# Expert blocks reordered, weight halves counted apart, low halves of the weights on VectorE

## The chip, the core and the metric

The kernel runs on one core of one Trainium2 chip. The metric is device microseconds of one execution. Inside a core, TensorE multiplies (and transposes, by a product with the identity), VectorE and ScalarE read its results from eight PSUM banks, GpSimd works between SBUF tensors and issues the indexed DMAs, and SyncE issues the other DMAs. The engines run their own instruction queues and meet through semaphores.

## The reference, cut to what matters

Three blocks follow one another: a cross attention, a self attention, and a mixture of four expert attentions with the two best experts per token. The change is in the third alone:

```python
for e in range(4):
    member = (top2 == e).any(-1)
    order = argsort(~member, stable=True)            # members first
    xg = take(x, order)                              # 4 sequences of 1024 tokens, 512 wide
    q, k, v = xg @ wq[e] + bq[e], xg @ wk[e] + bk[e], xg @ wv[e] + bv[e]   # 16 heads of 32
    att = softmax(where(valid, 0.5 * q @ k.T, -1e9))
    y = (att @ v) @ wo[e] + bo[e]
    out = out.at[order].add(wg * y)
x = x + out
```

As the tensors are reshaped in the kernel's call, a sequence is 32 tokens long for the attention, and each expert's members are packed into rows behind one another.

## The kernel before

The last phase, `moe_phase` (line 1491), runs over 19 *supertiles* of 512 packed rows. Supertile s does the attention of its four tiles of 128 rows, one per *slot* j = 0 to 3, and at the same time the projections k, q, v of supertile s + 1. A body is written for the first supertile, for the next to last (`near`) and for the last; the 16 between run in a hardware loop of two bodies, so that the jump back to the loop's head comes once in two supertiles.

Every product is made in three passes of reduced precision: an operand is split into a high half (ScalarE copies it to the fp32r type) and a low half (the rest, by a subtraction). For weights, `w_hi` (line 2087) makes the high half in two ScalarE instructions of 128x1024, and `w_lo` (line 1788) the low half in one GpSimd subtraction of 128x2048. One weight is made per slot: q in slot 0, the output weight in 1, v in 2, k of the supertile after next in 3. They pass through one raw tile, `w32`: SyncE may load the next weight (`load_w`, line 1654) only when the low half of the last is done.

TensorE's order is written by hand (`slot`, line 2013). A slot holds four products in eight *halves* h0 to h7 (`chunk`; the list `ORDER`, line 1500, says which: k0 k1 k2 o0, k3 q0 q1 o1, q2 q3 v0 o2, v1 v2 v3 o3). Their results go alternately to two banks, `bank_k`, so a product waits until the one before it but one was taken: k, q and v by ScalarE (`take`), o by VectorE's `residual`. Between the halves stand four *turns* (`turn`, line 1958) of the exponents, all into `bank_t`: ScalarE evicts turns 0 and 2 and VectorE 1 and 3 before. Then come the scores of the next slot, the sums over values (`sums`), and the turn of their result (`turn_sums`), both in `bank_o`. In slot 2 the codes of the next supertile are turned too (`turn_codes_last` to `bank_t`, `turn_codes` to `bank_o`), in slot 3 the rows (`turn_rows`, four, by turns in `bank_t` and `bank_o`; ScalarE and VectorE make their high and low halves, `rows_hi`, `rows_lo`).

VectorE's order in a slot before (line 2357): eviction of turns 1 and 3; four shifts of the next scores (`shift`: a maximum and an addition), the normalise of the sums after the second; `output`; the four totals of the exponents; in slot 2 the settings, edges and codes; in slot 3 two low halves of rows; `add_bias` and `residual` of the tile before; in slot 3 two more low halves.

ScalarE's order in a slot before (line 2183): turn 0, the high half of the output before, the next weight (which waits for its DMA), one take, turn 2, a take, four exponents, a take, and in slot 3 the rows. GpSimd's: writing out a tile by an indexed DMA, reading in one, the low half of the output (`output_lo`), the weight's low half.

Of the kernel before, what the change touches and what calls it, by code (L numbers as in the profile page):

```python
# [15 lines left out]
F32 = mybir.dt.float32  # L16
# [1474 lines left out]
def moe_phase(nc, scale, w_d, bias_d, bo_d, comp_d, tab_d, exp_d, v_d, out_d):  # L1491
# [29 lines left out]
    T_META, T_X = 12, (17, 18)  # L1521
    O_META, O_X = 6, (9, 10)

    def at_t(s, k):

        gone = (3 if k > T_META else 2) if isinstance(s, int) and s == LAST else 0
        return 5 + 19 * s + k - gone

    def at_o(s, k):

        gone = (3 if k > O_META else 2) if isinstance(s, int) and s == LAST else 0
        return 5 + 11 * s + k - gone
# [8 lines left out]
    with ExitStack() as ctx:  # L1541
# [108 lines left out]
        def _(sp):  # L1650
# [65 lines left out]
            sp.wait_ge(s_o, 2)  # L1716
            sp.wait_ge(s_t, 2)
# [12 lines left out]
            def body(s, b, next_half, first=False, near=False, last=False):  # L1730
# [25 lines left out]
                if not last:  # L1756
                    if not near:
                        load_w(e2, QQ, split_of(s, KQ))
# [4 lines left out]
                    store_v(s, n, 1)  # L1763
                    load_v(n, 0)
                    store_v(s, n, 2)
# [7 lines left out]
        def _(pool):  # L1773
# [14 lines left out]
            def w_lo(q, m, src):  # L1788

                wait(pool, s_seen, (s_w_hi, q))  # L1790
                nc.gpsimd.tensor_tensor(w[m][1][:], src, w[m][0][:].bitcast(F32), ALU.subtract).then_inc(s_w_split, 1)  # L1791
# [31 lines left out]
            def body(s, b, next_half, first=False, near=False, last=False):  # L1823
                def slot(j):
# [28 lines left out]
        def _(pe):  # L1853
# [21 lines left out]
            def output(s, j, part, at=None):  # L1875

                bank, u = at or use(s, ("o", j))
                if part == 0:
                    need(pe, s_o_split, s * SUP + j)
                    if j == 1:  # L1880
                        need(pe, s_w_split, split_of(s, OQ))
# [19 lines left out]
            def turn_rows(u_t, u_o, n, c):  # L1901
# [3 lines left out]
                bank, s_done, s_free, u = (bank_t, s_t, s_t_free, u_t) if c % 2 == 0 else (bank_o, s_o, s_o_free, u_o)  # L1905
# [84 lines left out]
            for c in range(C):  # L1990
                turn_rows(c // 2, c // 2, 0, c)
            turn_codes_last(2, 0)
            turn_codes(2, 0)
            for n, (what, g) in enumerate(FIRST):
                if g == 0:
                    pe.wait_ge(s_w_split, "kqv".index(what) + 1)
                if n == 0:
                    pe.wait_ge(s_t_free, 2)
                    pe.wait_ge(s_o_free, 2)
                for part in range(2):  # L2000
                    if what == "v":
# [3 lines left out]
            for c in range(C):  # L2005
                turn_rows(3 + c // 2, 3 + c // 2, 1, c)
# [3 lines left out]
            def body(s, b, next_half, first=False, near=False, last=False):  # L2010
                n = s + 1

                def slot(j):
# [49 lines left out]
                    if j == SUP - 1 and not last and not near:  # L2063
                        turn_rows(at_t(s, T_X[0]), None, n + 1, 0)
# [6 lines left out]
                    if j == SUP - 1 and not last and not near:  # L2071
                        turn_rows(None, at_o(s, O_X[0]), n + 1, 1)
                    half(7)
                    if j == SUP - 1 and not last and not near:
                        turn_rows(at_t(s, T_X[1]), None, n + 1, 2)
# [714 lines left out]
```

## Time and profile before

| | us |
|---|---|
| median of 3 runs | 3773.14 (3772.46 to 3774.91) |
| the profiled execution | 3768.62 |
| its span, first to last instruction | 3766.90 |

| engine | busy us | share of the span |
|---|---|---|
| TensorE, matmuls | 3272.9 | 87% |
| VectorE | 1999.6 | 53% |
| ScalarE | 1483.8 | 39% |
| GpSimd | 1085.9 | 29% |

The expert phase begins at about 2104 us of the span and ends with it. Times in timelines are us from the span's start. In a row of a timeline the first number is the start, the second the time taken, and the bracket at the end the engine's idle time ahead and what ended it. TensorE's granted clock is a share of full speed: 1.00 is 2.4 GHz, 0.50 is 1.2 GHz. A matmul's duration overlaps its neighbours', so TensorE's pace is read from starts.

### The profile page before, as it was taken

How to read it: one execution, taken by the hardware profiler on the slowest of the kernel's cores; microseconds unless marked ns; L12 is line 12 of the kernel's file. 1: busy time of each engine (PE TensorE's matmuls, PEld its weight loads, DVE VectorE, ACT ScalarE, POOL GpSimd, SP SyncE). 2: the span in 40 equal slices, each digit the busy share in tenths (PEclk: the TensorE clock that was granted, in tenths of full speed). 3: DMA queues.
4: the chain of work that ended last, by engine and by line, in shares of the span. 5: the costliest groups of instructions: out<-in, count | busy, mean ns of one | idle time of the engine just before them, and what ended most of it. 6: DMA issues, size and time to landing. Idle time of an engine off the chain costs nothing. (4 is left out here: it accounts for less than half of the span.)

```text
span 3766.9 us, 102354 instructions
## 1 busy us (share of the span) xinstructions
PE 3272.9 (87%) x37447; PEld 2558.9 (68%) x37447; DVE 1999.6 (53%) x3904; ACT 1483.8 (39%) x2968; POOL 1085.9 (29%) x859
## 2 busy tenths in 40 slices
PE   8579999999999956999972598888889888898896
PEld 6457777777777745777772477676667667676675
DVE  5135454544544455455451266666656656666575
ACT  3244544544445423333310244343433343343342
POOL 1012222222222211111124433333334333343332
PEclk9789999999999977999965799999999999999998
DMA  4541121221211145122133443343333433444331
GB/s 156 216 145 59 53 61 58 59 60 51 67 57 54 56 166 231 68 82 82 40 107 130 168 134 125 124 153 117 127 118 127 132 131 125 130 129 138 135 113 44
DMA packets 263323, 407.75 MB, mean 108 GB/s; under 512 B 85859, under 2 KB 151524, under 8 KB 248422
## 3 DMA queue, kind: packets, MB, share of 16 engines
q1 hardware_dynamic: 226982, 288.95, 23.9%
q10 hardware_dynamic: 18752, 63.25, 4.4%
q0 software_dynamic: 17280, 51.41, 3.8%
q8 instruction: 197, 3.23, 0.4%
q14 instruction: 112, 0.92, 0.1%
HBM read 288.48 MB, written 121.32 MB: 109 GB/s over the span
## 5 line engine op out<-in xcount | busy, mean ns | idle before, releaser
L1861 PE MATMUL e_bank_k<-e_xt,e_w 128*128 128x512 f32 x1824 | 519.2, 425 | 41.5 <-issue 35.8
L1861 PEld LDWEIGHTS e_bank_k<-e_xt,e_w 128*128 128x128 f32 x1824 | 339.4, 198 | 124.2 <-issue 56.8
L627 PE MATMUL c_bank_k<-c_cth,c_wk 128*128 128x512 f32 x1536 | 415.1, 412 | 0.8 <-DVE c_vend L920 0.8
L627 PE MATMUL c_bank_k<-c_wv,c_cth 128*128 128x512 f32 x1536 | 414.2, 411 | 0.0
L1791 POOL TENSOR_TENSOR e_w<-e_w,e_w 128x2048 fp32r<-128x2048 f32 x74 | 338.2, 4571 | 57.7 <-ACT e_w L2090 57.7
L788 ACT ACTIVATE c_probs<-c_bank_s,c_negmax 128x257 f32<-128x257 f32 x512 | 236.8, 473 | 288.3 <-DVE c_negmax L874 240.4
L1806 POOL DMA_INDIRECT out<-e_y,e_put x76 | 77.9, 1025 | 898.1 <-DVE e_y L2334 886.4
L868 DVE COPY c_v<-c_bank_k 128x512 f32<-128x512 f32 x256 | 177.0, 692 | 292.6 <-PE c_bank_k L627 290.7
L627 PEld LDWEIGHTS c_bank_k<-c_cth,c_wk 128*128 128x128 f32 x1536 | 271.2, 190 | 82.0 <-issue 26.4
L627 PEld LDWEIGHTS c_bank_k<-c_wv,c_cth 128*128 128x128 f32 x1536 | 269.3, 188 | 81.2 <-issue 26.0
L2140 ACT ACTIVATE e_ex<-e_ex 128x512 f32<-128x512 f32 x304 | 190.0, 630 | 317.0 <-DVE e_ex L2286 317.0
L2302 DVE COPY e_pt<-e_bank_t 128x512 f32<-128x512 f32 x152 | 104.5, 688 | 359.5 <-PE e_bank_t L1964 359.4
L1964 PE MATMUL e_bank_t<-e_ident,e_ex 128*128 128x128 f32 x1216 | 194.6, 285 | 113.5 <-ACT e_pt L2149 48.6
L1964 PEld LDWEIGHTS e_bank_t<-e_ident,e_ex 128*128 128x128 f32 x1216 | 152.1, 147 | 181.6 <-issue 150.7
L1861 PE MATMUL e_bank_k<-e_w,e_xt 128*128 128x512 f32 x912 | 251.9, 421 | 1.1 <-POOL e_w L1791 1.1
L1861 PE MATMUL e_bank_k<-e_w,e_oth 128*128 128x512 f32 x912 | 247.6, 415 | 4.0 <-POOL e_oth L1812 4.0
L2284 DVE TENSOR_REDUCE e_negmax<-e_bank_s 128x4 f32<-128x512 f32 x304 | 207.7, 683 | 47.9 <-PE e_bank_s L1952 47.9
L2286 DVE TENSOR_TENSOR e_ex<-e_bank_s,e_negmax 128x512 f32<-128x512 f32 x304 | 210.2, 692 | 39.3
L775 ACT ACTIVATE c_kt<-c_bank_k,c_bias 128x512 f32<-128x512 f32 x256 | 176.6, 690 | 136.7 <-PE c_bank_k L627 135.9
L560 POOL TENSOR_TENSOR c_cth<-c_ct,c_cth 128x1024 fp32r<-128x1024 f32 x64 | 152.9, 2389 | 239.2 <-ACT c_cth L770 239.2
L2090 ACT ACTIVATE e_w<-e_w 128x1024 fp32r<-128x1024 f32 x148 | 147.8, 1049 | 163.3 <-DMA e_w<-w 163.3
L1174 PE MATMUL a_bank_p<-a_xn,a_w 128*128 128x512 f32 x768 | 193.4, 404 | 21.5 <-DMA a_xn<-xn_scratch 21.5
(246 smaller groups left out, 5739.0 us busy)
## 6 DMA issues: line engine op xcount, KB each, us to landing
e_w<-w SPq DMA_DIRECT2D x74, 1024.0 KB, 5.2
e_vw<-values_scratch SPq DMA_DIRECT2D x152, 256.0 KB, 2.8
c_ct<-ctx_t SPq DMA_DIRECT2D x128, 256.0 KB
rows_scratch<-c_pad ACTq DMA_DIRECT2D x4, 5168.0 KB, 20.5
e_xr<-rows_scratch SPq DMA_DIRECT2D x19, 1024.0 KB, 8.0
values_scratch<-e_vs SPq DMA_DIRECT2D x76, 256.0 KB, 3.0
xn_scratch<-n_xt ACTq DMA_DIRECT2D x16, 1024.0 KB, 5.8
a_xn<-xn_scratch ACTq DMA_DIRECT2D x16, 1024.0 KB
```

Source lines behind the costliest of these rows:

```text
L560: nc.gpsimd.tensor_tensor(cth[b][1][:], ct[b][:], cth[b][0][:].bitcast(F32), ALU.subtract).then_inc(s_ct_lo, 1)
L627: last = nc.tensor.matmul(bank_k[k][:], lhs, rhs, start=(c == 0 and q == 0), stop=(c == CC - 1 and q == 2))
L775: nc.scalar.activation(kt[b][:, g, :, 0:LM], bank_k[k][:].rearrange("p (s k) -> p s k", s=PAIR), ACT.Identity, bias=bias[:, 1, g:g + 1]).t ...
L788: nc.scalar.activation(probs[b][:, r, :], bank_s[r][:, 0:LK], ACT.Exp, bias=negmax[b][:, r:r + 1], accum_out=total[b][:, r:r + 1]).then_in ...
L868: nc.vector.tensor_copy(v[b][:, s, u, :], bank_k[k][:]).then_inc(s_k_free[k], 1)
L1174: last = nc.tensor.matmul(out, lhs, rhs, start=(c == 0 and n == 0), stop=(c == C - 1 and n == 2))
L1791: nc.gpsimd.tensor_tensor(w[m][1][:], src, w[m][0][:].bitcast(F32), ALU.subtract).then_inc(s_w_split, 1)
L1861: last = nc.tensor.matmul(bank_k[bank][:], lhs, rhs, start=(c == 0 and q == 0), stop=(c == C - 1 and q == 2))
L1964: last = nc.tensor.transpose(bank_t[:, g * P:(g + 1) * P], ex[:, r, g, :], ident[:])
L2140: nc.scalar.activation(ex[:, r], ex[:, r], ACT.Exp, scale=scale).then_inc(s_exp, 1)
L2284: nc.vector.tensor_reduce(negmax[:, r, :], bank, X, ALU.max, negate=True).then_inc(s_max, 1)
L2286: nc.vector.tensor_tensor(ex[:, r], bank, bc_last(negmax[:, r, :], P), ALU.add).then_inc(s_shift, 1)
```

## The change

The raw weight is split in two halves of 128x1024 that are counted apart: ScalarE signals each, and TensorE waits for the second only ahead of a product's second half. In the loop VectorE makes the low halves, each in one subtraction: the first after its turn, the second after the second shift (in slots 0 to 2 after the normalise). GpSimd keeps only the four weights ahead of the loop. Besides:

- VectorE evicts only turn 3; ScalarE evicts 0, 1 and 2, and makes its weight halves after turn 2 and after the second take.
- VectorE makes settings and edges right after its turn in slot 2. There the release of `bank_t` after the codes comes ahead of the totals, and the main codes come between the totals.
- In slot 3, rows turns 0, 1 and 2 go to `bank_t` and only turn 3 to `bank_o`; `sums` comes after two further halves and the first rows turn; VectorE's normalise and output stand between the low halves of the rows, and its totals at the end.
- SyncE loads q's weight after the store of v1 and loads the next values after the store of v2.

The counters `at_t` and `at_o` are renumbered for this. The core of the diff:

```diff
             def load_w(e, m, q):
-                need(sp, s_w_split, q)
+                need(sp, s_w_split, 2 * q)
...
                     if not near:
-                        load_w(e2, QQ, split_of(s, KQ))
                         for g in (2, 3):
...
                     store_v(s, n, 1)
+                    if not near:
+                        load_w(e2, QQ, split_of(s, KQ))
+                    store_v(s, n, 2)
                     load_v(n, 0)
-                    store_v(s, n, 2)
...
-                    what = (QQ, OQ, VQ, KQ)[j]
-                    if (last and j == 1) or (near and j < 3) or not (last or near):
-                        w_lo(split_of(s, what), what, w32[:])
...
             def chunk(s, k, part):
                 what, g = ORDER[k]
                 if what == "k" and g == 0:
-                    need(pe, s_t_free, at_t(s - 1, T_X[part]) + 1)
-                    need(pe, s_o_free, at_o(s - 1, O_X[part]) + 1)
-                if part == 0 and g == 0 and what in "qv":
-                    need(pe, s_w_split, split_of(s, QQ if what == "q" else VQ))
-                if part == 0 and g == 0 and what == "k":
-                    need(pe, s_w_split, split_of(s - 1, KQ))
+                    need(pe, s_t_free, at_t(s - 1, T_X[1 + part]) + 1)
+                    if part == 1:
+                        need(pe, s_o_free, at_o(s - 1, O_X) + 1)
+                    need(pe, s_w_split, 2 * split_of(s - 1, KQ) - 1 + part)
+                if g == 0 and what in "qv":
+                    need(pe, s_w_split, 2 * split_of(s, QQ if what == "q" else VQ) - 1 + part)
...
                     half(3)
+                    if j == SUP - 1:
+                        inputs = not last and not near
+                        half(4)
+                        half(5)
+                        if inputs:
+                            turn_rows(at_t(s, T_X[0]), n + 1, 0)
+                        sums(s, j)
+                        if inputs:
+                            turn_rows(at_t(s, T_X[1]), n + 1, 1)
+                        half(6)
+                        turn_sums(s, j)
+                        if inputs:
+                            turn_rows(at_t(s, T_X[2]), n + 1, 2)
+                        half(7)
+                        if inputs:
+                            turn_rows(at_o(s, O_X), n + 1, 3)
+                        return
                     sums(s, j)
...
                     if j == 0 and not last:
-                        next_w(s, QQ, use(s - 1, ("q", 3)))
-                    elif j == 1:
-                        next_w(s, OQ, use(s, ("o", 0)))
...
-                    take(0)
+                        take(0)
+                        turned(s, j, 1)
+                    else:
+                        turned(s, j, 1)
+                        take(0)
                     turned(s, j, 2)
+                    next_weight(0)
                     take(1)
+                    next_weight(1)
                     if not (last and j == SUP - 1):
                         exps(m + 1)
                     take(2)
...
+            def w_lo(q, m, k):
+                need(dve, s_w_hi, 2 * q - 1 + k)
+                c = slice(2 * k, 2 * k + 2)
+                nc.vector.tensor_tensor(w[m][1][:, c], w32[:, c], w[m][0][:, c].bitcast(F32),
+                                        ALU.subtract).then_inc(s_w_split, 1)
...
-                    turned(s, j, 1)
-                    turned(s, j, 3)
+                    turned(s, j, HG - 1)
+                    if meta:
+                        settings(n, 1 - b, next_half)
+                        edges(n, 1 - b)
+                    what = (QQ, OQ, VQ, KQ)[j]
+                    weight = (last and j == 1) or (near and j < 3) or not (last or near)
+                    if weight:
+                        w_lo(split_of(s, what), what, 0)
                     for r in range(HG):
                         if more:
                             shift(m + 1, r)
-                        if r == 1:
+                        if r == 1 and j < SUP - 1:
                             normalise(s, j)
...
+                        if r == 1 and weight:
+                            w_lo(split_of(s, what), what, 1)
+                    if j == SUP - 1:
+                        if inputs:
+                            rows_lo(n + 1, 0)
+                        normalise(s, j)
+                        if inputs:
+                            rows_lo(n + 1, 1)
+                        output(s, j, b)
+                        if inputs:
+                            rows_lo(n + 1, 2)
+                            rows_lo(n + 1, 3)
+                        finish()
                     else:
...
+                        output(s, j, b)
+                        if meta:
+                            codes_last(n, 1 - b, at_t(s, T_META))
+                    for r in range(HG):
+                        if more:
+                            total_of(m + 1, r)
+                        if meta and r == 1:
+                            codes_main(n, 1 - b, at_o(s, O_META))
+                    if j < SUP - 1:
+                        finish()
```

`finish` is the former `add_bias` and `residual`.

## Rows read from the trace of the kernel before

**Rows 1.** The page, part 1: busy time, share and instructions of each engine.

```profile
PE 3272.9 (87%) x37447; PEld 2558.9 (68%) x37447; DVE 1999.6 (53%) x3904; ACT 1483.8 (39%) x2968; POOL 1085.9 (29%) x859
```

**Rows 2.** Busy times by stretch: length, engines, granted clock, DMA share, GB/s.

```profile
2304.56:3592.12 1287.56, 1131.38 (x12555) 897.98 (x12556) 794.85 (x1350) 513.38 (x840) 472.28 (x240) 0.95 0.40 129
2842.40:2845.80 3.40, 3.39 (x11) 2.74 (x12) 1.76 (x3) 0.48 (x1) 1.03 (x1) 0.58 0.47 163
3358.40:3361.80 3.40, 3.38 (x17) 2.72 (x18) 1.77 (x3) 1.45 (x4) 1.03 (x1) 1.00 0.62 189
```

**Rows 3.** Who waited for whom, 2304 to 3592: total us, times, longest.

```profile
PE e_bank_t L1964 <- ACT e_pt L2149: 36.6, 15, 3.7
PE e_bank_k L1861 <- issue: 35.5, 14, 5.2
...
PE e_bank_t L1964 <- DVEq L2261: 33.0, 15, 2.2
PE e_bank_t L1908 <- DVE e_xt L2277: 27.8, 15, 2.4
...
PE e_bank_t L1964 <- DVE e_pt L2302: 19.4, 26, 0.9
```

**Rows 4.** Timeline of TensorE, one supertile and the loop jump after it.

```profile
2840.85 0.63 PE L1908 MATMUL e_bank_t<-e_ident,e_xr 128*128 128x128 f32 x4 [2.36 <-DVE e_xt L2277]
...
2848.87 0.60 PE L1964 MATMUL e_bank_t<-e_ident,e_ex 128*128 128x128 f32 x4
...
2850.71 0.60 PE L1964 MATMUL e_bank_t<-e_ident,e_ex 128*128 128x128 f32 x4
...
2860.90 0.60 PE L1964 MATMUL e_bank_t<-e_ident,e_ex 128*128 128x128 f32 x4
2861.71 1.64 PE L1861 MATMUL e_bank_k<-e_xt,e_w 128*128 128x512 f32 x6 [0.21 <-ACT e_kt L2113]
...
2887.66 0.63 PE L1964 MATMUL e_bank_t<-e_ident,e_ex 128*128 128x128 f32 x4 [2.07 <-ACT e_pt L2149]
...
2902.41 0.63 PE L1964 MATMUL e_bank_t<-e_ident,e_ex 128*128 128x128 f32 x4 [2.15 <-DVEq L2261]
...
2929.64 2.90 PE L1861 MATMUL e_bank_k<-e_xt,e_w 128*128 128x512 f32 x6 [4.67 <-issue]
```

**Rows 5.** Groups by line: busy us, mean ns of one, idle before.

```profile
L1791 POOL TENSOR_TENSOR e_w<-e_w,e_w 128x2048 fp32r<-128x2048 f32 x74 | 338.2, 4571 | 57.7 <-ACT e_w L2090 57.7
...
L862 DVE TENSOR_TENSOR c_wk<-c_w,c_wk 128x1024 fp32r<-128x1024 f32 x1 | 1.2, 1225 | 31.0 <-ACT c_wk L762 31.0
```

**Rows 6.** Timeline of VectorE: slot 0, then slot 2 of one supertile.

```profile
2851.45 0.69 DVE L2302 COPY e_pt<-e_bank_t 128x512 f32<-128x512 f32 x1 [2.88 <-PE e_bank_t L1964]
2852.74 0.69 DVE L2284 TENSOR_REDUCE e_negmax<-e_bank_s 128x4 f32<-128x512 f32 x1 [0.59 <-PE e_bank_s L1952]
...
2854.18 0.68 DVE L2284 TENSOR_REDUCE e_negmax<-e_bank_s 128x4 f32<-128x512 f32 x1
...
2856.50 0.69 DVE L2308 TENSOR_TENSOR e_on<-e_bank_o,e_inv 128x512 f32<-128x512 f32 x1 [0.79 <-PE e_bank_o L1977]
...
2864.44 0.75 DVE L2334 SCALAR_TENSOR_TENSOR e_y<-e_bank_k,e_wt,e_x 128x512 f32<-128x512 f32 x1 [0.26 <-DVE e_x L2324]
...
2900.59 0.18 DVE L2240 TENSOR_TENSOR e_wt<-e_mt,e_tb 128x16 f32<-128x16 f32 x1 [0.19 <-issue]
...
2904.44 0.75 DVE L2324 SCALAR_TENSOR_TENSOR e_x<-e_bo,e_wt,e_x 128x512 f32<-128x512 f32 x1 [0.46 <-DVE e_codes_q L2269]
```

**Rows 7.** Timeline of ScalarE at the end of slot 3.

```profile
2838.78 0.60 ACT L2126 ACTIVATE e_vs<-e_bank_k 128x512 f32<-128x512 f32 x1 [2.81 <-DMA values_scratch<-e_vs]
```

**Rows 8.** Timeline in the self attention: VectorE's addition alone, then with GpSimd.

```profile
1853.70 0.69 DVE L1441 TENSOR_TENSOR a_x<-a_x,a_bo 128x512 f32<-128x512 f32 x1
...
1899.40 1.30 POOL L1150 TENSOR_TENSOR a_oth<-a_ot,a_oth 128x512 fp32r<-128x512 f32 x1 [1.54 <-ACT a_oth L1335]
1899.45 1.80 DVE L1441 TENSOR_TENSOR a_x<-a_x,a_bo 128x512 f32<-128x512 f32 x1 [0.79 <-DMA a_x<-x_scratch]
```

More of the change, by code:

```diff
@@ L2070, in slot @@
                         turn_codes(at_o(s, O_META), n)
-                    if j == SUP - 1 and not last and not near:
-                        turn_rows(None, at_o(s, O_X[0]), n + 1, 1)
                     half(7)
-                    if j == SUP - 1 and not last and not near:
-                        turn_rows(at_t(s, T_X[1]), None, n + 1, 2)
-                        turn_rows(None, at_o(s, O_X[1]), n + 1, 3)
                 for j in range(SUP):
@@ L2160, in _ @@
                 act.wait_ge(s_w_first[m], 16)
-                w_hi(q + 1, m, w_first[m])
+                for k in range(2):
+                    w_hi(m, w_first[m], k)
                 if q == 0:
                     for c in range(C):
-                        rows_hi(0, c, c // 2, None)
+                        rows_hi(0, c, c if c < 3 else 0, None)
             for what, g in FIRST:
@@ L2195, in take, with next_weight @@
                             values(s, n, g)
+                    def next_weight(k):
+                        if j == 0 and not last:
+                            next_w(s, QQ, use(s - 1, ("q", 3)), k)
+                        elif j == 1:
+                            next_w(s, OQ, use(s, ("o", 0)), k)
+                        elif j == 2 and not last:
+                            next_w(s, VQ, use(s - 1, ("v", 3)), k)
+                        elif j == 3 and not last and not near:
+                            next_w(s, KQ, use(s, ("k", 3)), k)
                     turned(s, j, 0)
@@ L2361, in slot, with finish @@
                     before = not (first and j == 0)
-                    turned(s, j, 1)
-                    turned(s, j, 3)
+                    meta = j == 2 and not last
+                    inputs = j == SUP - 1 and not last and not near
+                    def finish():
+                        if before:
+                            add_bias(ps_, pj, pb)
+                            residual(ps_, pj, pb, use(s, ("o", j)))
+                        else:
+                            bank, u = use(s, ("o", 0))
+                            dve.wait_ge(s_k[bank], u + 1)
+                            dve.sem_inc(s_k_free[bank], 1)
+                    turned(s, j, HG - 1)
[6 more added lines that the diff above has]
+                        w_lo(split_of(s, what), what, 0)
                     for r in range(HG):
@@ L2366, in slot @@
                             shift(m + 1, r)
-                        if r == 1:
+                        if r == 1 and j < SUP - 1:
                             normalise(s, j)
-                    output(s, j, b)
-                    if more:
-                        total_of(m + 1)
-                    if j == 2 and not last:
-                        settings(n, 1 - b, next_half)
-                        edges(n, 1 - b)
-                        codes_last(n, 1 - b, at_t(s, T_META))
-                        codes_main(n, 1 - b, at_o(s, O_META))
-                    inputs = j == SUP - 1 and not last and not near
-                    if inputs:
-                        rows_lo(n + 1, 0)
-                        rows_lo(n + 1, 1)
-                    if before:
-                        add_bias(ps_, pj, pb)
-                        residual(ps_, pj, pb, use(s, ("o", j)))
-                    else:
-                        bank, u = use(s, ("o", 0))
-                        dve.wait_ge(s_k[bank], u + 1)
-                        dve.sem_inc(s_k_free[bank], 1)
-                    if inputs:
-                        rows_lo(n + 1, 2)
-                        rows_lo(n + 1, 3)
+                        if r == 1 and weight:
[11 more added lines that the diff above has]
+                        finish()
+                    else:
+                        output(s, j, b)
+                        if meta:
+                            codes_last(n, 1 - b, at_t(s, T_META))
+                    for r in range(HG):
+                        if more:
[4 more added lines that the diff above has]
+                        finish()
                 for j in range(SUP):
```

113 lines of the change are left out of this document (56 added, 57 removed).

## The prediction

> **What bounds the kernel now.** I read the page's busy shares first [rows 1]: TensorE has work in 87% of the span, VectorE in 53%, GpSimd in 29%. So TensorE is the engine to watch, and taking 4.6 us per weight off GpSimd is worth nothing in itself. The change touches only the last phase, so next comes the table by stretches: 15 supertiles of the loop, from the first turn of a last slot to the same turn 15 supertiles on, take 1287.56 us, 85.84 us each, at a mean granted clock of 0.95 [rows 2]. Then the view of who waited for whom over the same stretch [rows 3]. TensorE's idle time per supertile (total over 15) is 2.44 us behind ScalarE's evictions of turns, 2.20 behind VectorE's release of bank_t after the codes, 1.85 behind VectorE's low halves of the rows, 1.29 behind its evictions of turns. The 35.5 us of "issue" are another thing: seven of the fourteen are jumps back to the loop's head, like the 4.67 us at 2929.64 [rows 4]; the change leaves them.
>
> In TensorE's timeline [rows 4] the reader finds the places. With no wait, one half product and one turn take 1.84 us (2848.87 to 2850.71). Slot 1's first half is 0.21 us late; slot 2's last turn (2887.66) waits 2.07 us; slot 3's first turn (2902.41) 2.15; the third rows turn (2840.85) 2.36. A wait costs a little more than its idle time, because without it the next instruction would have overlapped the one before: 2860.90 to 2861.71 is 0.81 where 0.35 is usual, 0.46 for an idle 0.21; behind the other waits I count 0.17 more (estimate). So the four groups cost 7.78 + 4.73 x 0.17 = 8.6 us per supertile (71 waits in 15 supertiles, 4.73 each), and slot 1's first half 0.4.
>
> The clock takes more. The 3.40 us behind the 2.36 us wait had 0.58; the same work behind a wait of 1.55 us had 1.00 [rows 2]. These are the levels 1.2 and 2.4 GHz, mixed in the first. A mean of 0.95 is 0.05 x 85.84 = 4.3 us of full clock per supertile; I put 1.4 of it behind the waits in slot 3 and at the rows, the rest behind the loop jump and slot 2's wait (a choice, not a row). What the change could touch is then 8.6 + 0.4 + 1.4 = 10.4 us per supertile.
>
> **What the change takes away.** Turn 1 goes from VectorE to ScalarE, and ScalarE's weight half comes after its third turn instead of before. Slot 2's last turn then no longer stands behind a DMA that ScalarE awaits, and turns no longer stand behind VectorE's residual. Settings go ahead of the codes and three of the four totals behind their release, so slot 3's first turn is free. ScalarE's v3 no longer waits for a store (2.81 us at 2838.78, [rows 7]) queued on SP behind a weight load, since that load now stands behind the store of v1; the store of v2 behind it is needed only half a slot later. All of the 8.6 us goes, if nothing comes in its place.
>
> **What it adds.** VectorE gets two subtractions of 128x1024 per slot. The same operation and shape took 1225 ns on VectorE in another phase, against 4571 ns on GpSimd for both halves [rows 5]; behind one another they are spaced about 0.07 closer, 1.15. So 2.3 us per slot, 9.2 per supertile, on an engine with 794.85 / 15 = 53 us of work in 85.8. Its share isn't the question; what stands behind the halves on its queue is: shift, exponent, ScalarE's eviction, the bank.
>
> Slot 0 to slot 1. VectorE starts its last eviction 0.74 us after the turn (2850.71, 2851.45), waits 0.59 us for scores, and 0.79 before the normalise [rows 4, 6]. The first half fills the 0.59 and 0.56 of the 0.79: free. The second has no wait ahead of it, so the last shift is 1.15 us later. Slot 1's first half waits for that chain already (shift, exponent, k2, bank), so its 0.46 grows to 1.6. In slot 1 the same 1.15 falls into free time: its first product bank comes back at about the moment TensorE wants it. I count 0.15 for these ties.
>
> Slot 2 to slot 3. VectorE from its last eviction to the end of the residual takes 12.99 + 0.75 in a plain slot (2851.45 to 2864.44), and settings and codes 3.85 more (2900.59 to 2904.44) [rows 6]: 17.6. With two halves less the 1.4 of waits that they and the settings fill it is 18.5; with 0.74 ahead and 0.14 to wake TensorE 19.4 after the last turn. TensorE, without waits, would come to v2, whose bank that residual frees, 14.75 - 2.32 + 4.03 = 16.5 us after that turn (2887.66 to 2902.41 less the wait there, then a turn and two steps of 1.84) [rows 4]. So 2.9 us are lost, half of it early, since v0's second half needs the second weight half, which the program puts behind the normalise. I add 0.2 for meetings with GpSimd, below: 3.1.
>
> Slot 3. The second rows turn now needs the first one's low half, on the same bank, and that stands behind all shifts. After the last turn: 0.74, eviction 0.60, half 1.15, two shifts 2.88, half 1.15, two shifts 2.88, then exponent, v3, rows high, rows low in series, about 2.6 at the 0.60 to 0.69 of one [rows 6, 7]: 12.1 us (estimate from these rows). TensorE is there after 10.19 - 1.49 = 8.7 (slot 0's stretch, 2850.71 to 2860.90, less a half product). Lost 3.4, where 2.0 was lost at the rows before. An idle 3.2 us is longer than the 2.36 that brought the clock down, so I charge 0.42 x 3.40 = 1.4, taken as 1.3, in every supertile. The waits on half weights are satisfied mostly; 0.1.
>
> Sum per supertile: 1.6 + 0.15 + 3.1 + 3.4 + 1.3 + 0.1 = 9.65 in place of 10.4: 0.75 less. The loop runs 16, the first and the next to last supertile make about one more: 17 x 0.75 = 12.8. Ahead of the loop three rows turns in four instead of two share bank_t, a step of a turn and two evictions, about 2 us, twice: +4. GpSimd's eight halves there stay hidden, the first product waits for codes. The last supertile has one weight; I take it at nothing (its second half, 1.15, against shorter waits between turns). So -9. The profiled execution took 3768.62 us, 1.7 over its span of 3766.90; the median of the runs is 4.5 above it. 3768.6 - 9 = 3759.6, on the median's footing 3764.
>
> Unknown costs, both ends. New waits on TensorE between halves: 0 (a satisfied wait leaves the step at 1.84) to 0.2 each for six, +1.1 per supertile. The slow clock behind slot 3: 0 to 1.4. GpSimd freed earlier issues its row DMAs earlier: no gain, since add_bias hardly waits for them. SP's moved load: nothing, for q's weight is needed only after the third turn of the next slot. A row shows what meeting can cost: VectorE's addition with two SBUF inputs took 0.69 alone and 1.80 when GpSimd's subtraction of 1.30 had begun 0.05 us before it [rows 8], ending 0.55 after it. So 0 to 1.1 for a meeting.
>
> The Trainium skill, page "SBUF — State Buffer", section "SBUF: two separate sides", says that VectorE and GpSimd share one pair of ports as an exclusive lock: an operation of VectorE with two SBUF inputs and a GpSimd operation that reads SBUF shut each other out for the whole instruction. The rows just named agree (1.80 for 0.69). It speaks against a change that puts exactly such an operation on VectorE while GpSimd keeps a subtraction of its own in each slot; by it alone the time is the second rival's.
>
> **Rivals.** (1) More is gained: slot 3's chain comes out a half weight shorter (1.15) and two evictions of 0.3 less, so the idle time at the rows stays where the clock held (1.55). Then 3.4 becomes 1.7 and the 1.3 goes: 2.9 x 17 = 49 us more, 3715. For it: VectorE's waits around scores. Against it: none of them lies in slot 3 behind the second half. (2) Slower: the meetings decide. In slots 2 and 3 GpSimd's subtraction comes behind the residual of the slot before and two DMA issues, and VectorE's first half comes behind the same residual and an eviction; there VectorE is the late one. At 1.1 us for each of two per supertile, less the 0.2 counted, 2.0 x 17 = 34: 3798. It decides from the point where GpSimd's subtraction begins ahead of the half; if VectorE begins first, GpSimd waits and nothing is lost. (3) It doesn't do what it says: v's weight still lands too late in slot 2, ScalarE's queue stands with q3 and the exponents behind it, and slot 2's 2.4 us wait comes back behind the third turn; 0.75 turns to about zero and more: 3773 to 3785.
>
> **How the numbers follow.** Forecast 3764, own range 3745 to 3782, chance 0.5 (0.28 faster, 0.17 same, 0.05 slower; the unknowns are as large as the sum). Rival 1: 0.2 (0.17 faster, 0.03 same). Rival 2: 0.2, slower. Rival 3: 0.1, half same, half slower. A measurement of this kernel tells about 0.2%, 7.5 us, from no change. Together 0.45, 0.25, 0.30. The range runs from 3722 to 3803: it leaves out a bit over half of rival 1 and the tail of rival 2.
>
> **What would show it.** In the trace after: no wait of slot 2's last turn on ScalarE and none of slot 3's first turn on VectorE; 128x1024 subtractions on VectorE of 1.2 us, longer only where GpSimd overlaps; idle TensorE of about 1.4 us at slot 1's first half, 1 to 2 us at v0's second half and at v2, 3 us at the second rows turn with a clock near 0.58 behind it. Wrong would be: rows turns that wait under 2 us (rival 1), subtractions of 1.5 to 2.3 us (rival 2), or ScalarE waiting for a weight in slot 2 while TensorE waits for it.

## The result, and the profile after

The changed kernel takes 3791.76 us (3790.30 to 3793.56) against 3772.46 (3765.97 to 3774.91) for the one before, runs of one chip: a ratio of 1.0049, 95% interval 1.0033 to 1.0064. It is slower by 19 us, half a per cent. The forecast was 3764, that is faster by 9. The profiled execution took 3793.56 us, with a span of 3791.8 against 3766.9. Ratios here and below are of runs in one state; one of e1's four executions took 6279.85 us in the slower one and is left out of its ratio.

The busy time of the engines after (the page's first part, the answer to [rows 1]):

```profile
PE 3280.6 (87%) x37447; PEld 2577.2 (68%) x37447; DVE 2155.9 (57%) x3972; ACT 1529.6 (40%) x3044; POOL 761.0 (20%) x791
```

The work went where the diff sends it: VectorE has 156 us more, GpSimd 325 less. What TensorE waited for in the loop, 2304 to 3592 us, to set beside [rows 3] (engine, line, what it waited for, total us, times, longest):

```profile
PE e_bank_t L1909 <- DVE e_xt L2299: 72.9, 15, 4.9
PE e_bank_k L1862 <- DVE e_w L2306: 40.7, 15, 2.7
PE e_bank_k L1862 <- issue: 22.9, 7, 3.5
PE e_bank_k L1862 <- ACT e_kt L2125: 20.2, 15, 1.4
PE e_bank_k L1862 <- DVE e_y L2363: 5.7, 10, 0.9
```

All three groups of waits for turns are gone (ScalarE's evictions, VectorE's, the release behind the codes). In their place stand the second rows turn (72.9 / 15 = 4.86 us each), the second half of v0, which waits for VectorE's second weight half (2.71), and slot 1's first half (1.35).

The next table is worked out from the starts of TensorE's turns: the mean length of each stage over 17 supertiles, in us. The last three columns are kernels of the experiments below.

| stage | before | after | e1 | e3 | f3 |
|---|---|---|---|---|---|
| codes to slot 3's first turn | 4.12 | 1.83 | 1.83 | 1.83 | 1.83 |
| slot 3, first to fourth turn | 6.75 | 6.11 | 6.53 | 6.53 | 6.27 |
| fourth turn to the last rows turn | 15.06 | 19.77 | 18.67 | 17.12 | 15.15 |
| last rows turn to slot 0's fourth turn | 11.10 | 9.66 | 9.53 | 9.79 | 9.55 |
| slot 0's fourth turn to slot 1's first | 10.19 | 10.19 | 10.19 | 10.18 | 10.18 |
| slot 1, first to fourth turn | 6.94 | 7.12 | 7.12 | 6.07 | 6.00 |
| slot 1's fourth turn to slot 2's first | 11.65 | 11.60 | 11.65 | 11.60 | 11.60 |
| slot 2, first to fourth turn | 8.35 | 5.88 | 5.94 | 5.51 | 5.51 |
| slot 2's fourth turn to the codes | 11.15 | 14.53 | 12.21 | 10.95 | 11.86 |
| sum | 85.30 | 86.69 | 83.67 | 79.57 | 77.94 |

The difference of 1.39 us per supertile, times 17, is 23.6 of the 24.9 us between the two profiled executions. The turns give back 2.29 + 0.64 + 2.47, the stage with the loop's jump 1.44; the two stages with VectorE's weight halves ahead of a wait take 4.71 and 3.38.

Why these two are so long is in the timelines of GpSimd and VectorE (start, time taken, engine, line, operation; in brackets the idle time ahead). Slot 2's start and slot 3's, GpSimd first:

```profile
2904.98 1.03 POOL L1802 DMA_INDIRECT e_x<-out,e_put  x1 [0.30 <-issue]
2906.02 1.30 POOL L1816 TENSOR_TENSOR e_oth<-e_ot,e_oth 128x512 fp32r<-128x512 f32 x1
...
2843.06 1.02 POOL L1802 DMA_INDIRECT e_x<-out,e_put  x1 [0.30 <-issue]
2844.10 1.28 POOL L1816 TENSOR_TENSOR e_oth<-e_ot,e_oth 128x512 fp32r<-128x512 f32 x1
...
2905.82 1.55 DVE L2262 TENSOR_TENSOR e_wt<-e_mt,e_tb 128x16 f32<-128x16 f32 x1
...
2843.90 2.58 DVE L2306 TENSOR_TENSOR e_w<-e_w,e_w 128x1024 fp32r<-128x1024 f32 x1
```

VectorE's weight half takes 2.58 us in slot 3, though the same line's median is 1.216. In slot 2 it is the settings' first operation, 128x16, that takes 1.55; where nothing is beside it, it takes 0.17 (e5 below). Both end only after `output_lo` of GpSimd (L1816) has ended: 2906.02 + 1.30 = 2907.32 and 2905.82 + 1.55 = 2907.37; the half ends 1.10 behind it, so hardly any of it was done before. It is so in every supertile: `output_lo` overlaps the settings 18 times (16 of them take 1.54 to 1.56 us) and the first half of slot 3 17 times, and all of these 17 take over 2 us. This is the second rival's mechanism, with its two *meetings* (overlaps of a VectorE operation with a GpSimd one) per supertile; but in slot 2 it is the settings that meet `output_lo`, not the half.

### The profile page after: what moved, and what is told of

Same layout as the page of the kernel before. It is cut to its first block and busy times, and to the rows that moved or that the text cites. A ratio compares the mean times of both kernels' runs of the same rounds, so it can differ in the third digit from the quotient of the medians.

```text
span 3791.8 us, 102529 instructions
## 1 busy us (share of the span) xinstructions
PE 3280.6 (87%) x37447; PEld 2577.2 (68%) x37447; DVE 2155.9 (57%) x3972; ACT 1529.6 (40%) x3044; POOL 761.0 (20%) x791
## 5 line engine op out<-in xcount | busy, mean ns | idle before, releaser
L1862 PE MATMUL e_bank_k<-e_xt,e_w 128*128 128x512 f32 x1824 | 504.4, 415 | 51.0 <-ACT e_kt L2125 25.8
L1862 PEld LDWEIGHTS e_bank_k<-e_xt,e_w 128*128 128x128 f32 x1824 | 329.1, 192 | 133.4 <-issue 66.2
L1862 PE MATMUL e_bank_k<-e_w,e_oth 128*128 128x512 f32 x912 | 270.9, 444 | 4.0 <-POOL e_oth L1816 4.0
L1862 PEld LDWEIGHTS e_bank_k<-e_w,e_xt 128*128 128x128 f32 x912 | 168.2, 194 | 99.6 <-issue 62.8
L2161 ACT ACTIVATE e_pt<-e_bank_t 128x512 f32<-128x512 f32 x228 | 136.3, 598 | 202.2 <-PE e_bank_t L1965 202.2
L1862 PEld LDWEIGHTS e_bank_k<-e_w,e_oth 128*128 128x128 f32 x912 | 184.1, 213 | 42.1 <-POOL e_oth L1816 4.4
L1909 PE MATMUL e_bank_t<-e_ident,e_xr 128*128 128x128 f32 x228 | 47.2, 345 | 191.0 <-DMA e_xr<-rows_scratch 98.8
L2102 ACT ACTIVATE e_w<-e_w 128x1024 fp32r<-128x1024 f32 x148 | 156.0, 1056 | 123.8 <-DMA e_w<-w 123.5
L2306 DVE TENSOR_TENSOR e_w<-e_w,e_w 128x1024 fp32r<-128x1024 f32 x144 | 199.1, 1382 | 5.7 <-DVE e_edge L2269 5.6
```

The source lines that it names most:

```text
L1862: last = nc.tensor.matmul(bank_k[bank][:], lhs, rhs, start=(c == 0 and q == 0), stop=(c == C - 1 and q == 2))
L2102: nc.scalar.activation(w[m][0][:, c], src[:, c], ACT.Copy).then_inc(s_w_hi, 1)
L2161: nc.scalar.activation(pt[:, r].rearrange("p g n -> p (g n)"), bank_t[:], ACT.Copy).then_inc(s_t_free, 1)
L2306: nc.vector.tensor_tensor(w[m][1][:, c], w32[:, c], w[m][0][:, c].bitcast(F32), ALU.subtract).then_inc(s_w_split, 1)
```

## The experiments

Each kernel is named by its label's first letters. Each group of kernels ran on one chip beside the kernel before, which gave 3773.18 (e1 to e4), 3766.99 (e5 to e8) and 3767.23 us (d1, f1 to f3). So across groups ratios or the sums of the stages are the fairer comparison.

**e1: are the meetings the loss?** One move on GpSimd takes the subtraction out of VectorE's way:

```diff
+                    if one:
+                        output_lo(m - 1)
                     if j > 1:
                         rows_in(s, j, b)
-                    if one:
-                        output_lo(m - 1)
```

> The changed kernel with one move on GpSimd: output_lo stands ahead of the row load (rows_in) instead of behind it, so that in slots 2 and 3 its subtraction begins 1.0 to 1.3 us earlier, against VectorE's settings (slot 2) and first weight half (slot 3). Theory M (meetings): the two long operations, 1.55 for the settings and 2.58 for the half, fall to below 0.5 and 1.4; TensorE's idle time at the second rows turn goes from 4.9 to about 3.6 us and at v0's second half from 2.7 to about 1.5; 2.4 to 2.7 per supertile, 17 supertiles, 41 to 46 us and some slow clock less: 3738 to 3752 against 3791.8. Theory L (the length of VectorE's halves on the path, meetings or not): the meeting falls into time that something else waits for, under 8 us either way, 3784 to 3795. Theory R (three rows turns behind one another on one bank): as L.

Measured 3738.12 us, ratio 0.9903 (0.9872 to 0.9935): 54 us less than the changed kernel (55 by the ratios, 51 by the stages), and faster than the kernel before. GpSimd and VectorE at the same places of e1, slot 2 and slot 3:

```profile
2795.89 1.28 POOL L1816 TENSOR_TENSOR e_oth<-e_ot,e_oth 128x512 fp32r<-128x512 f32 x1
2797.33 1.03 POOL L1802 DMA_INDIRECT e_x<-out,e_put  x1 [0.16 <-issue]
2815.48 1.03 POOL L1810 DMA_INDIRECT out<-e_y,e_put  x1 [17.11 <-DVE e_y L2363]
2816.53 1.28 POOL L1816 TENSOR_TENSOR e_oth<-e_ot,e_oth 128x512 fp32r<-128x512 f32 x1
2817.97 1.84 POOL L1802 DMA_INDIRECT e_x<-out,e_put  x1 [0.16 <-issue]
...
2796.98 0.23 DVE L2262 TENSOR_TENSOR e_wt<-e_mt,e_tb 128x16 f32<-128x16 f32 x1
...
2817.65 1.25 DVE L2306 TENSOR_TENSOR e_w<-e_w,e_w 128x1024 fp32r<-128x1024 f32 x1
```

1.55 has become 0.23 and 2.58 has become 1.25. TensorE's waits, 2304 to 3500 us:

```profile
PE e_bank_t L1909 <- DVE e_xt L2299: 49.6, 14, 3.6
PE e_bank_k L1862 <- issue: 22.4, 7, 3.6
PE e_bank_k L1862 <- DVE e_w L2306: 20.2, 14, 1.8
PE e_bank_k L1862 <- ACT e_kt L2125: 18.8, 14, 1.3
PE e_bank_k L1862 <- DVE e_y L2363: 12.8, 15, 0.9
```

The second rows turn waits 49.6 / 14 = 3.54 instead of 4.86, v0's second half 1.44 instead of 2.71: 1.32 and 1.27, each meeting's 1.3 in full. The stages give 3.0 per supertile. What is above the waits goes with the clock: behind its 2.7 us wait the half product of v0 took 1.64 to 2.90 us in the changed kernel, behind 1.4 it takes 1.63 or 1.64 every time in e1's loop (timelines of TensorE, one of the longest after, and then e1). The granted clock over the 3.4 us from the first of these two rows was 0.54, from the second 1.00. A wait behind the residual that grows from 0.4 to 0.85 takes part of it back.

```profile
2914.20 2.90 PE L1862 MATMUL e_bank_k<-e_w,e_xt 128*128 128x512 f32 x6 [2.68 <-DVE e_w L2306]
```
```profile
2804.05 1.64 PE L1862 MATMUL e_bank_k<-e_w,e_xt 128*128 128x512 f32 x6 [1.42 <-DVE e_w L2306]
```

**e2 and e4: which part of the change costs, the order or the move?** e2 keeps the new order and gives the loop's halves back to GpSimd (two subtractions of 128x1024 behind `output_lo`); e4 is the kernel before with the move alone:

```diff
                     turned(s, j, 3)
+                    if weight:
+                        w_lo(split_of(s, what), what, 0)
                     for r in range(HG):
...
                             normalise(s, j)
+                        if r == 1 and weight:
+                            w_lo(split_of(s, what), what, 1)
```

The edit of e2 on GpSimd (VectorE's two calls are taken out):

```diff
+                    what = (QQ, OQ, VQ, KQ)[j]
+                    if (last and j == 1) or (near and j < 3) or not (last or near):
+                        w_lo(split_of(s, what), what, w32[:])
                     if j == 1:
                         rows_in(s, 0, b)
                         rows_in(s, 1, b)
```

> The changed kernel with the loop's low halves back on GpSimd, two subtractions of 128x1024 behind output_lo, each counted; everything else of the new order stays. Theory M: only the half's 1.36 in slot 3 comes back, the settings of slot 2 still meet output_lo: about 23 to 30 us less, 3762 to 3769. Theory L: all that the halves put on the path goes: 1.15 at slot 1's first half, 2.3 between slots 2 and 3, 3.7 at the second rows turn, 7.1 x 17 = 121 us less, about 3670, lower still where the clock stays up. Theory R: the second rows turn keeps over 3 us of its 4.9, so 1.15 + 2.3 + 1.5 = 5 x 17 = 85 less, about 3707. Against all of them: GpSimd's second half ends some 3 us later than VectorE's, and if v0 or o1 waits for it, 1 us per supertile, 17 us, comes back.

> The kernel before with one part of the change alone: VectorE makes the low halves (first behind its two turns, second behind the normalise), in the order of before, GpSimd none. Theory L: each half that stands ahead of shifts comes late to the exponents: 1.15 more at slot 1, 2.3 between slots 2 and 3, 2.3 at the rows, with a meeting of about 1.2 in some slots: 4 to 7 x 17, 3840 to 3890 against 3772. Theory R, by which the new order carries the loss: 3772 to 3785. Theory M: slower by the meetings alone, 1.3 to 2.7 x 17, 3795 to 3820.

e4 took 3874.63, ratio 1.0268 (1.0242 to 1.0294): the move alone costs 101 us, and of its 144 halves the longest takes 1.74 us, so meetings are a small part. In e4 TensorE waits for the two halves with one count, 32.5 / 13 = 2.5 us a time; what of the 101 is the halves' length and what that late count was not told apart. e2 took 3755.56, ratio 0.9961 (0.9938 to 0.9984): the order alone gains 0.4%, far less than any theory but M expected, and 6 us more than M did. Waits of e2, TensorE's and VectorE's, 2304 to 3500 us:

```profile
PE e_bank_k L1865 <- DVE e_y L2366: 53.2, 28, 3.4
...
DVE e_x L2356 <- DMA e_x<-out,e_put: 55.6, 14, 4.5
```

In slot 1 the two row loads stood behind GpSimd's halves, so `add_bias` waited 4 us for the rows and TensorE for the residual. No theory had this. And in slot 2 the settings met `output_lo` and the first half, one behind the other, or the half alone (2.15 to 3.55 us in all the loop's supertiles):

```profile
3318.52 1.27 POOL L1816 TENSOR_TENSOR e_oth<-e_ot,e_oth 128x512 fp32r<-128x512 f32 x1
3319.74 2.39 POOL L1794 TENSOR_TENSOR e_w<-e_w,e_w 128x1024 fp32r<-128x1024 f32 x1
...
3318.72 3.46 DVE L2265 TENSOR_TENSOR e_wt<-e_mt,e_tb 128x16 f32<-128x16 f32 x1
```

**e3: what does the length of VectorE's halves cost in all?** They keep their places and counts, and shrink to 8 columns of each 512:

```diff
-                nc.vector.tensor_tensor(w[m][1][:, c], w32[:, c], w[m][0][:, c].bitcast(F32),
+                nc.vector.tensor_tensor(w[m][1][:, c, 0:8], w32[:, c, 0:8], w[m][0][:, c, 0:8].bitcast(F32),
```

> The changed kernel with VectorE's halves cut to 8 of 512 columns each (the other columns of the low halves are left out; the output weight's are zeroed once, and the others hold what was there), at their places and with all their waits and counts; the new order stays whole. It measures what the length of the halves costs. Theory L: 1.05 instead of 1.15 at slot 1, 2.1 between slots 2 and 3, 3.5 at the rows: 6.7 x 17 = 113 less, about 3678. Theory M: only the 1.36 of slot 3, about 3768. Theory R: about 3710, the second rows turn keeping over 3 us. If it is within 8 us of the kernel with the halves on GpSimd, that engine's own halves cost nothing; if it is more than 15 us below it, they do.

Measured 3665.75, ratio 0.9722 (0.9692 to 0.9751): 126 us below the changed kernel, 12 below theory L's 3678. The meetings are not what it saves. `output_lo` stands where it did, and in slot 3 the short half waits for it in all 17 supertiles, 1.44 to 1.57 us where it takes 0.17 alone:

```profile
2780.47 1.29 POOL L1817 TENSOR_TENSOR e_oth<-e_ot,e_oth 128x512 fp32r<-128x512 f32 x1
...
2780.26 1.55 DVE L2307 TENSOR_TENSOR e_w<-e_w,e_w 128x16 fp32r<-128x16 f32 x1
```

Theory M expected this meeting to go and little more; it was wrong on both, so the length of the halves costs much by itself. How much of the 126 it is can't be had by taking off e1's 54, since e3 still pays the meeting in slot 3. In slot 2 the settings still meet `output_lo` (0.85 to 1.11 us), but TensorE hardly waits for the half behind them: 1.1 us in all at v0, 40.7 in the changed kernel. The second rows turn still waits:

```profile
PE e_bank_t L1910 <- DVE e_xt L2300: 41.5, 15, 2.8
```

That is 2.77 us each, with the meeting ahead of it. Without halves on VectorE and without that meeting (e6 below) it is 29.6 / 15 = 1.97: this much belongs to the new order itself (before: 1.85).

**d1: who wins a meeting?** The prediction said that VectorE, if it begins first, loses nothing; in the changed kernel its records begin 0.20 us ahead of GpSimd's and it loses all. d1 puts `output_lo` ahead of the load in slots 0 to 2; in slot 3 it stays behind and waits besides for the first score:

```diff
+                    if j == 3:
+                        if not last:
+                            need(pool, s_s, HG * (m + 1) + 1)
+                        output_lo(m - 1)
```

> The changed kernel with output_lo ahead of the row load in slots 0 to 2; in slot 3 it stays behind the row load and waits besides for TensorE's first score of the next slot, so that it begins about 0.5 us after VectorE's first half has begun instead of 0.2. Theory F (the engine that begins first keeps the port for its whole instruction, and the 0.2 us lead in the changed kernel was a lead in the record only): the half takes 1.2 us, output_lo takes longer than its 1.3 by what is left of the half, and the time is that of output_lo ahead of the load, 3735 to 3750. Theory G (GpSimd's subtraction takes the port from VectorE whenever it comes): the half takes 2.5 us and 17 x 1.1 of the gain of 54 us is given back, 3752 to 3765.

Measured 3734.15, ratio 0.9905 (0.9883 to 0.9928). Slot 3 of d1:

```profile
2817.62 1.03 POOL L1802 DMA_INDIRECT e_x<-out,e_put  x1 [0.30 <-issue]
2819.23 1.60 POOL L1816 TENSOR_TENSOR e_oth<-e_ot,e_oth 128x512 fp32r<-128x512 f32 x1 [0.58 <-PE e_bank_s L1957]
...
2818.46 1.22 DVE L2310 TENSOR_TENSOR e_w<-e_w,e_w 128x1024 fp32r<-128x1024 f32 x1
```

With a lead of 0.77 us the half takes its 1.22, and GpSimd's subtraction 1.60 instead of 1.28. So theory G is out; theory F fits, if a lead of 0.20 in the records is not one (the time is 1 us under its range). Nor is one of 0.43, in the changed kernel's first supertile:

```profile
2235.16 1.30 POOL L1816 TENSOR_TENSOR e_oth<-e_ot,e_oth 128x512 fp32r<-128x512 f32 x1
...
2234.73 2.82 DVE L2306 TENSOR_TENSOR e_w<-e_w,e_w 128x1024 fp32r<-128x1024 f32 x1
```

But d1 changed two things. In every meeting of the expert phase, in all these kernels, that VectorE lost though its record began first, GpSimd's subtraction came straight behind another GpSimd instruction; in d1 GpSimd had been idle for 0.35 to 0.62 us. Which of the two decides was not tested. The row load beside it, 0.84 us ahead of the half as in the changed kernel, holds nothing up.

**e5 to e8: the other waits, one at a time, on e1 (e6 on e2).** e5 moves `settings` and `edges` ahead of VectorE's turn, into its idle time; e7 puts the second rows turn behind h6; e8 puts the second weight half behind the fourth shift in slots 0 and 3 (in this order):

```diff
-                    turned(s, j, HG - 1)
                     if meta:
                         settings(n, 1 - b, next_half)
                         edges(n, 1 - b)
+                    turned(s, j, HG - 1)
...
+                        half(6)
                         if inputs:
                             turn_rows(at_t(s, T_X[1]), n + 1, 1)
-                        half(6)
...
-                        if r == 1 and weight:
+                        if r == (1 if j in (1, 2) else 3) and weight:
```

> The kernel with output_lo ahead of the row load (3738) and VectorE's settings and edges of slot 2 ahead of its turn, where it idles 2.5 us, instead of behind it. Theory L (what stands ahead of VectorE's halves and shifts in slot 2 is on the path): the first half begins 1.09 us earlier, and TensorE's waits at v0's second half (1.35 per supertile) and behind the residual (0.85) shrink by about 1.1 in all: 17 x 1.1 = 19, about 3719. Theory M (only the meetings count, and they are gone): within 5 us of 3738.

> The kernel with output_lo ahead of the row load (3738) and, in slot 3, the second rows turn behind h6 instead of ahead of it. Theory R (the second rows turn waits on one bank for the first one's low half behind all shifts, 3.5 us per supertile, and the clock falls behind that wait): 1.5 us of work stands in the wait, so 17 x 1.5 = 25 and up to 17 x 0.8 more where the clock stays up: 3700 to 3713. Theory S (the wait only moves to the third turn, or to the first product of the next supertile, which needs all four): within 8 us of 3738.

> The kernel with output_lo ahead of the row load (3738) and VectorE's second weight half behind the fourth shift instead of the second in slots 0 and 3. Theory L: two shifts and exponents come 1.15 us earlier in both; TensorE's 1.34 at slot 1's first half falls to about 0.2 and its 3.5 at the second rows turn to about 2.4: 2.25 per supertile, 17 x 2.25 = 38, about 3700, and some clock. Theory T (VectorE's total is what counts, not where the half stands): within 8 us of 3738.

| kernel | us | ratio, 95% | sum of the stages | of e1 |
|---|---|---|---|---|
| e1 | 3738.12 | 0.9903 (0.9872 to 0.9935) | 83.67 | |
| e5 | 3722.86 | 0.9882 (0.9865 to 0.9898) | 82.82 | -0.85 x 17 = -14 |
| e7 | 3716.39 | 0.9860 (0.9843 to 0.9877) | 82.27 | -1.40 x 17 = -24 |
| e8 | 3703.35 | 0.9832 (0.9816 to 0.9849) | 81.96 | -1.71 x 17 = -29 |

Each is near what theory L or R expected, e5 and e8 a quarter short. By the ratios the steps are smaller, 8, 16 and 27 us, and e5's interval overlaps e1's. In e8 slot 1's wait for k2's bank fell to 3.2 / 15 = 0.2, but 12 us more were spent behind the residual: the wait moved on to slot 1's third half, which takes 1.0 of it, and e8 gains at the second rows turn alone. TensorE's waits in e8, 2304 to 3500 us:

```profile
PE e_bank_t L1909 <- DVE e_xt L2299: 36.1, 15, 2.4
PE e_bank_k L1862 <- issue: 27.7, 7, 4.6
PE e_bank_k L1862 <- DVE e_y L2363: 25.0, 28, 1.0
PE e_bank_k L1862 <- DVE e_w L2306: 19.7, 14, 1.5
PE e_bank_k L1862 <- ACT e_kt L2125: 3.2, 15, 0.2
```

e6 mends e2 (`output_lo` first, settings ahead of the turn, and GpSimd's halves behind the row loads):

```diff
+                    if j == 1:
+                        rows_in(s, 0, b)
+                        rows_in(s, 1, b)
                     what = (QQ, OQ, VQ, KQ)[j]
                     if (last and j == 1) or (near and j < 3) or not (last or near):
                         w_lo(split_of(s, what), what, w32[:])
-                    if j == 1:
-                        rows_in(s, 0, b)
-                        rows_in(s, 1, b)
```

> The kernel with the halves on GpSimd (3755.6), with GpSimd's order mended: output_lo, then the row loads (in slot 1 both), then the two halves; and VectorE's settings ahead of its turn. Theory Q (GpSimd's halves cost 90 us against the short ones because they hold up the row loads of slot 1, for which VectorE's add_bias waits 4 us, and the settings): the 53 us that TensorE waits behind the residual in 15 supertiles fall to 13, and v0's 12 to below 5: 3.1 per supertile, 17 x 3.1 = 53, about 3703, and down to 3670 (the short halves: 3666) if the settings' 2.3 us were on the path as well. Theory P (GpSimd's halves slow VectorE through the shared port wherever they stand): 3735 to 3756.

Measured 3679.39, ratio 0.9768 (0.9752 to 0.9784). Theory Q holds: with its own DMAs no longer behind them, GpSimd's slow halves (2.4 us each) cost less than VectorE's fast ones (1.2): e5, with the same two edits and the halves on VectorE, is at 0.9882. What the row loads and what the settings gave e6 was not told apart. Its wait at the second rows turn:

```profile
PE e_bank_t L1912 <- DVE e_xt L2302: 29.6, 15, 2.0
```

**f1 to f3: together.** f1 is e1 with e5, e7 and e8; f2 is e6 with e7's edit; f3 is f2 with the first weight halves of slots 1 and 2 on VectorE:

```diff
-                        w_lo(split_of(s, what), what, w32[:])
+                        w_lo(split_of(s, what), what, w32[:], (0, 1) if j in (0, 3) else (1,))
```

> The halves on VectorE with the four single edits together: output_lo ahead of the row load, settings ahead of the turn, second half behind the fourth shift in slots 0 and 3, second rows turn behind h6. If the parts add up: 3738 - 15 - 35 - 22 = 3666. The last two shorten the same wait (2.4 left of 3.5 with one, 1.5 with the other), so up to 10 less is gained: 3665 to 3680.

> The halves on GpSimd behind the row loads (3679) with the second rows turn behind h6. If the 2.0 us that TensorE waits there per supertile are covered by 1.5 us of work: 17 x 1.5 = 25 less and some clock, 3645 to 3655; if the wait moves to the third turn, 3665 to 3680.

> As the one before, but in slots 1 and 2 the first weight half is VectorE's and the second GpSimd's; in slots 0 and 3 both stay on GpSimd. With all on GpSimd TensorE waited 26 us in 15 supertiles for GpSimd's halves, all in slots 1 and 2 (o1, v0): most of this goes, 1.5 per supertile, 25 us, unless VectorE's first half in slot 2 brings back v0's wait for VectorE (0.75 per supertile with settings ahead): 3622 to 3645 if the rows turn pays as well, 3650 to 3660 if it doesn't.

f1 took 3685.86, ratio 0.9773 (0.9750 to 0.9796), 6 above its range: e7 and e8 shorten the same wait, and the loop's jump, 3.2 us in e1 and 1.7 in e7, is 28.9 / 7 = 4.1 in f1. f2 took 3656.54, ratio 0.9703 (0.9681 to 0.9724), 2 above its range. f3 took 3640.03, ratio 0.9653 (0.9631 to 0.9675): 3.5% below the kernel before, within its range and the fastest here. TensorE's waits in f3, 2304 to 3450 us:

```profile
PE e_bank_t L1914 <- DVE e_xt L2304: 24.6, 30, 1.1
PE e_bank_k L1867 <- issue: 19.1, 7, 3.4
PE e_bank_k L1867 <- POOL e_w L1796: 12.3, 14, 0.9
PE e_bank_k L1867 <- DVE e_y L2368: 8.7, 15, 0.9
PE e_bank_k L1867 <- ACT e_kt L2130: 3.1, 15, 0.2
```

## Why the prediction was wrong

The sign was wrong, by one term: "I add 0.2 for meetings with GpSimd". The meetings cost 2.59 us of TensorE's idle time per supertile (1.32 + 1.27), 44 us in 17, and 54 with what followed in the clock (e1). With the 54 in place of the 3 counted, and 17 less for the loop's jump (below), -9 becomes +25, the 24.9 us between the two profiled executions; so the other misses about cancel. The second rival had the mechanism, both slots and the number of meetings, and gave 3798; its price of 1.1 each was near 1.3. That 3798 itself came so near is luck in part: it has 37 us for the meetings, 17 too little, and nothing for the jump's 17. It got a chance of 0.2 where it deserved more than half, because of its own condition: "if VectorE begins first, GpSimd waits and nothing is lost". The half does begin first in the records, by 0.20 us, and loses. Both operations are timed by the same residual through chains of fixed length, so the meeting came the same way in every supertile; a case of 0.2 us either way should not have been priced at a tenth of a meeting.

The rest, point by point:

- The waits for turns go: right. Slot 2's turns 8.35 to 5.88, slot 3's first turn 2.29 earlier. Rival 3's first half happened, its second did not: in slot 2 ScalarE still waits for v's weight in 10 of the 15 supertiles, up to 2.3 us (49.3 us in all and up to 4.4 before), but no turn of TensorE waits for ScalarE any more, and VectorE's halves don't either.

```profile
ACT e_w L2102 <- DMA e_w<-w: 12.6, 10, 2.3
```

- Slot 1's first half 1.6 with its overlap, idle 1.4: right, 1.35 idle. e8 shows the reason to be the one given (the second half has no wait ahead of it): 0.2 with that half two shifts later, though slot 1 took as long, since the wait moved on.
- Slot 2 to slot 3, 2.9 without meetings: e1 has 1.44 at v0 and 0.85 behind the residual, 2.3. Over-sized by 0.6.
- Slot 3, idle 3.2 without the meeting: e1 has 3.54 (the terms of the chain add up to 12.0, not 12.1, which changes little). Rival 1's 1.55 was far off.
- Slow clock behind the rows: right in kind, and a little under-sized. In the changed kernel the granted clock is 0.52 behind the 4.86 us wait, 0.48 x 3.36 = 1.6 us of full clock where 1.3 was charged, and 1.00 a few us on; in e1 it is 0.50 over 3.31 us behind a wait of 3.54.

```profile
2856.06:2859.42 3.36, 3.36 (x11) 2.76 (x12) 1.15 (x2) 0.60 (x1) 0.00 (x0) 0.52 0.90 302
2862.04:2865.62 3.58, 3.56 (x20) 2.71 (x19) 2.22 (x4) 1.77 (x3) 0.00 (x0) 1.00 0.01 2
```

- The loop's jump, "the change leaves them": wrong, to the good. It cost 4.67 us in [rows 4]; after, it costs 22.9 / 7 = 3.3, and the half product behind it, 2.90 us each time before, takes 1.63 to 2.33. The fourth stage is 14.63 us with the jump before and 12.27 after, 16.5 us in seven jumps (18.6 in e1): most of why e1, which is the change without meetings, came to 3738 and not to the forecast's 3764. In the ten supertiles without a jump the stage falls from 8.62 to 7.83; there the slow clock behind the rows now comes before the stage begins.
- Ahead of the loop and behind it, +4: the stages leave 24.9 - 23.6 = 1.3 for all that lies outside them.

## What to carry to other kernels

Before giving VectorE an operation with two SBUF inputs, write down where GpSimd's operations stand at that moment; if both are released by the same event, as here, a meeting can come in every turn of the loop (17 of 17), and is then priced in full. A lead of 0.2 or 0.4 us in the records did not decide it here: move one of the two well clear. And the speed of an operation (1.2 us against 2.4 for the same half) matters less than what is queued behind it: here the slower engine, with its DMAs put first, gave the faster kernel.

## What the runs showed of the hardware

VectorE's subtraction 128x1024 with two SBUF inputs lost 1.36 us to GpSimd's subtraction of 1.28 when its record began 0.20 us earlier, as much and more at 0.43 (2.82 in all), and nothing when it began 0.77 earlier behind an idle GpSimd; then GpSimd lost 0.3. The Trainium skill, page "SBUF — State Buffer", section "SBUF: two separate sides", gives the shared pair to whichever starts first, for the whole instruction; the last of these agrees, the others only if the records don't show the true order. The Trainium skill, page "Perfetto Trace Analysis", section "GPSIMD Engine Instruction", says that a GpSimd span in a profile is to be treated as unreliable; no run here shows when the engine took the port.

Two GpSimd subtractions behind one another kept a VectorE operation of 0.17 us waiting for both: in e2 it began 0.20 us after the first's record and took 3.46, to the end of the second (the rows at 3318). A GpSimd row DMA did not delay a half that began 0.84 us after it (d1), but was itself delayed by one that began 0.32 before it: 1.84 instead of 1.03 (e1).

The idle time at the loop's jump is not fixed: 4.8 us before (the longer ones), 3.3 after, 3.2 in e1, 11.6 / 7 = 1.7 in e7, where TensorE's waits for rows stand right ahead of the jump, and 4.1 in f1, where these waits are shorter. It looks as if waiting ahead of the jump pays part of it; that was not tested.
